# Rows and router logits from one product, and a probability mask by VectorE's minimum

**Profile.** The page is one execution under the profiler, slowest core; times in us unless marked ns, Lnnn a source line. Parts: engine busy times, 40 slices in busy tenths (PEclk is TensorE's granted clock), DMA queues, the critical chain, the costliest instruction groups (busy, mean ns, idle before and its releaser), DMA issues. The chain is left out here.

```text
span 2764.0 us, 33703 instructions
## 1 busy us (share of the span) xinstructions
PE 2310.9 (84%) x12546; PEld 1605.2 (58%) x12546; DVE 1297.5 (47%) x2316; ACT 877.4 (32%) x1693; POOL 627.2 (23%) x770
## 2 busy tenths in 40 slices
PE   4999979778776788699888966999888996699995
PEld 3444448446554466599866744555545665566664
DVE  4777633466653565775351233454424554322222
ACT  1455545332231422533143422333224222122221
POOL 4111020432333234331113742000013000122222
PEclk9999989788887689799978976999978996699998
DMA  3000000300000403000031330000000004411113
GB/s 81 1 1 2 1 31 1 29 1 1 1 1 1 125 3 99 9 1 1 1 120 33 102 103 5 1 1 1 1 12 26 1 1 162 149 35 33 33 29 110
DMA packets 48988, 93.08 MB, mean 34 GB/s; under 512 B 17938, under 2 KB 33310, under 8 KB 47040
## 3 DMA queue, kind: packets, MB, share of 16 engines
q1 hardware_dynamic: 30120, 55.52, 6.2%
q0 software_dynamic: 15456, 26.42, 4.0%
q10 hardware_dynamic: 3256, 9.00, 1.1%
HBM read 68.13 MB, written 22.78 MB: 33 GB/s over the span
## 5 line engine op out<-in xcount | busy, mean ns | idle before, releaser
L656 PE MATMUL m_ps<-m_w,m_xt 128*128 (+1 forms) x744 | 295.0, 538 | 0.3 <-issue 0.3
L1013 DVE TENSOR_TENSOR m_hid<-m_act_g,m_ps 128x229 f32<-128x229 f32 (+1 forms) x168 | 64.6, 384 | 366.6 <-ACT m_act_g L826 366.6
L656 PEld LDWEIGHTS m_ps<-m_w,m_xt 128*128 128x128 f32 (+1 forms) x744 | 135.3, 193 | 102.2 <-issue 87.1
L690 PE MATMUL m_ps<-m_w,m_ht 114*128 (+2 forms) x744 | 179.0, 381 | 2.1 <-ACT m_y L847 1.5
L3091 DVE TENSOR_REDUCE ta_mx<-ta_ps_s 128x2 f32<-128x1024 f32 x128 | 150.7, 1219 | 50.3 <-PE ta_ps_s L2934 50.2
L1811 PE MATMUL sb_ps<-sb_uh,s_abc 128*128 128x276 f32 x768 | 152.6, 295 | 5.9 <-POOL sb_ul L1917 5.9
L763 POOL DMA_INDIRECT s_y<-m_y,m_slot x84 | 83.0, 989 | 292.9 <-ACT m_y L847 292.9
L3049 ACT ACTIVATE ta_pt<-ta_ps_s 128x1024 f32<-128x1024 f32 x128 | 124.6, 1023 | 67.7 <-PE ta_ps_s L2950 66.9
L690 PEld LDWEIGHTS m_ps<-m_w,m_ht 114*128 114x128 f32 (+2 forms) x744 | 133.0, 190 | 18.4 <-issue 3.4
L1811 PEld LDWEIGHTS sb_ps<-sb_uh,s_abc 128*128 128x128 f32 x768 | 124.4, 192 | 7.2 <-POOL sb_ul L1917 3.9
L826 ACT ACTIVATE m_act_g<-m_ps 128x229 f32<-128x229 f32 (+2 forms) x186 | 65.4, 352 | 195.3 <-PE m_ps L656 195.3
(11 more groups left out here) (761 smaller groups left out, 5202.3 us busy)
## 6 DMA issues: line engine op xcount, KB each, us to landing
m_w<-in_m_w SPq DMA_DIRECT2D x8, 2144.0 KB, 9.1
m_w<-in_m_w SPq DMA_DIRECT2D x1, 5120.0 KB, 20.0
f_w<-in_f_w SPq DMA_DIRECT2D x27, 128.0 KB
tx_w<-in_L_txt_w SPq DMA_DIRECT2D x2, 1024.0 KB, 5.9
s_rows<-f_rows SPq DMA_DIRECT2D x2, 1008.0 KB
s_extra<-f_zero SPq DMA_DIRECT2D x1, 2016.0 KB
s_rows<-m_rows ACTq DMA_DIRECT2D x6, 336.0 KB
s_rows<-g_xn ACTq DMA_DIRECT2D x6, 336.0 KB
```

Source lines behind the costliest of these rows:

```text
L656: mm = nc.tensor.matmul(ps[0:n, u_bank(q, c), 0:2 * (f1 - f0)], xt[q % 2][:, k, 0:n], both[:, :, k, f0:f1], start=(k == 0), stop=(k == KD ...
L690: mm = nc.tensor.matmul(ps[0:n, Y_BANK, 0:D], ht[q % 2][0:FT[f], f, 0:n], of[0:FT[f], f * D:(f + 1) * D], start=(f == 0), stop=(f == NF - 1))
L1013: v.tensor_tensor(hid[q % 2][:, f0:f1], act_g[q % len(act_g)][:, f0:f1], ps[:, u_bank(q, c), f1 - f0:2 * (f1 - f0)], ALU.mult).then_inc(hi ...
```

**Old kernel.**

| | before |
|---|---|
| time, median of 3 runs | 2762.54 us (2761.4 to 2765.12) |
| profiled execution | 2765.85 us, span 2764.0 us |
| PE busy | 2310.9 us, 84% |
| PE weight load busy | 1605.2 us, 58% |
| DVE busy | 1297.5 us, 47% |
| ACT busy | 877.4 us, 32% |
| POOL busy | 627.2 us, 23% |
| mean granted TensorE clock | 0.883 of full |

**Reference program.**

```python
h = h + _L1_ffn_ref(_layernorm(h), ...)         # mixture, F = 192, with a shared expert
h = h + _L2_attn_ref(_layernorm(h), ...)        # 8 query heads of 32, one k and v head
...
h = h + _L3_ffn_ref(_layernorm(h), ...)         # mixture, F = 688

# the mixture's router
logits = x @ W_router                            # 8 experts
top_w, top_idx = top_k(f(logits), 2)
...
# L2 attention
wei = einsum('bqtd,bsd->bqts', q, k) * scale
wei = where(tril, wei, -inf)
out = einsum('bqts,bsd->bqtd', softmax(wei), v) @ Wp + bp
```

**Change tried.** In the mixtures one product per half of a tile has the identity (128 columns) and the centred router weights (8) as its moving operand, `both`, and gives rows and logits at once, the logits as two parts beside the rows in the tile's own bank. GpSimd places the identity in `both`. VectorE adds the two parts of the logits in groups of three tiles, after the statistics. No tile is turned before the router's weights are in. In the attention the mask products by key of the text are gone; VectorE takes, after the exp, the minimum of each diagonal block of `pt` with `cap` (0 where masked, 1e30 elsewhere), and the products with v wait for that.

```diff
@@ mixture, TensorE
-            for t in range(6):
-                turn_rows(t)
             pe.wait_ge(w_landed_r, 16)
             for k in range(KD):
                 mm = nc.tensor.matmul(ps[:, L_BANK, 256:256 + NE], g.avg[:], w_r[:, k, :], start=(k == 0),
                                       stop=(k == KD - 1))
             mm.then_inc(col_mean, 1)
             pe.wait_ge(w_centred, 1)
+            pe.wait_ge(eye_placed, KD)
             for t in range(RT):
                 if t >= 6:
                     pe.wait_ge(rows_ready, t - 5)
-                    turn_rows(t)
+                    pe.wait_ge(logits, t - 5)
                 for k in range(KD):
-                    mm = nc.tensor.matmul(ps[0:RN, L_BANK, t * NE:(t + 1) * NE], h_tiles[:, k, t, :],
-                                          w_c[:, k, :], start=(k == 0), stop=(k == KD - 1))
-            mm.then_inc(logits, 1)
+                    mm = nc.tensor.matmul(ps[0:RN, t % 6, k * (P + NE):(k + 1) * (P + NE)], h_tiles[:, k, t, :],
+                                          both[:, k, :], start=True, stop=True)
+                mm.then_inc(h_turned, 1)
@@ mixture, GpSimd
+            for k in range(KD):
+                nc.gpsimd.tensor_copy(turned_columns(k), g.ident[:]).then_inc(eye_placed, 1)
@@ mixture, VectorE
+            def take_logits(i):
+                lo, hi = groups[i]
+                n = hi - lo
+                at = ps[0:RN, lo % 6:lo % 6 + n]
+                chain.step(v.tensor_copy(parts_lg[:, lo:hi, :], at[:, :, 0:NE]))
+                v.tensor_tensor(parts_lg[:, lo:hi, :], parts_lg[:, lo:hi, :], at[:, :, NE + D:NE + D + NE],
+                                ALU.add).then_inc(logits, n)
+
             v.memset(ones[:], 1.0)
             v.memset(all_ones[:], 1.0)
-            statistics(0)
             dve.wait_ge(w_landed_r, 16)
             dve.wait_ge(col_mean, 1)
             for k in range(KD):
-                mean = v.tensor_tensor(w_c[:, k, :], w_r[:, k, :], ps[:, L_BANK, 256:256 + NE], ALU.subtract)
+                mean = v.tensor_tensor(logit_columns(k), w_r[:, k, :], ps[:, L_BANK, 256:256 + NE], ALU.subtract)
             mean.then_inc(w_centred, 1)
+            statistics(0)
+            take_logits(0)
...
             for i in range(len(groups)):
                 if i + 1 < len(groups):
                     statistics(i + 1)
+                    take_logits(i + 1)
                 reciprocals(i)
@@ attention, TensorE, scores by key
-                        by_key(o[:, :, c:c + T - t * P], b, I + t * P, I + (t + 1) * P, s, t * P, False)
-                        mm = masked(o[:, :, c:c + P], w.mask_k)
+                        by_key(o[:, :, c:c + T - t * P], b, I + t * P, I + (t + 1) * P, s, t * P, True)
@@ attention, TensorE, products with v
-                pe.wait_ge(act_took, by_act["P", m])
+                if j == 0:
+                    pe.wait_ge(act_took, by_act["P", m])
+                else:
+                    pe.wait_ge(masked_done, (NTL - 1) * s + j)
@@ attention, VectorE
+            chain.step(nc.vector.tensor_scalar(cap[:], w.mask_k[:].bitcast(F32), 0.0, BIG, ALU.is_ge, ALU.mult))
...
+            def mask_probabilities(i):
+                dve.wait_ge(act_took, by_act["P", i])
+                for c in (0, 2 * P) if of_unit(i)[1] == NTL - 1 else (0,):
+                    p = pt[:, i % 4, :, c:c + P]
+                    last = ve.tensor_tensor(p, p, cap[:].rearrange("p (a n) -> p a n", a=1).to_broadcast([P, 2, P]),
+                                            ALU.min)
+                last.then_inc(masked_done, 1)
...
+                if 0 <= i < UNITS and of_unit(i)[1] > 0:
+                    mask_probabilities(i)
                 if 0 <= i + LEAD < UNITS:
                     maxima(i + LEAD)
```

More of the change, by code:

```diff
@@ L387, in mixture @@
         w_r = sc.sb("w_r", [P, KD, NE])
-        w_c = sc.sb("w_c", [P, KD, NE])
+        both = sc.sb("both", [P, KD, P + NE])
+        parts_lg = sc.sb("parts_lg", [RN, RT, NE])
         bias = sc.sb("bias", [P, NE])
@@ L464, in mixture @@
         w_centred = sc.sem("w_centred")
+        eye_placed = sc.sem("eye_placed")
         h_turned = sc.sem("h_turned")
@@ L507, in mixture, with turned_columns, logit_columns, turned_row @@
         h_tiles = g.h[:].rearrange("p k (q t) -> p k t q", t=RT)
+        def turned_columns(k):
+            return both[:, k, NE:NE + P] if k == 0 else both[:, k, 0:P]
+        def logit_columns(k):
+            return both[:, k, 0:NE] if k == 0 else both[:, k, P:P + NE]
+        def turned_row(t):
+            return ps[0:RN, t % 6, NE:NE + D]
         def after(engine, semaphore, n):
@@ L788, in normalize @@
                 for t in range(lo, hi):
-                    nc.scalar.activation(rows[:, t if shared else t % 15, :], ps[0:RN, t % 6, 0:D], ACT.Identity,
+                    nc.scalar.activation(rows[:, t if shared else t % 15, :], turned_row(t), ACT.Identity,
                                          bias=nbias[:, t:t + 1], scale=rstd[:, t:t + 1]).then_inc(rows_ready, 1)
@@ L875, in statistics @@
                     dve.wait_ge(h_turned, t + 1)
-                    chain.step(v.bn_stats(stats[:, t, :], ps[0:RN, t % 6, 0:D]))
+                    chain.step(v.bn_stats(stats[:, t, :], turned_row(t)))
                 for t in range(lo, hi):
@@ L903, in _ @@
             dve.wait_ge(norm_ready, len(groups))
-            dve.wait_ge(logits, 1)
-            raw = ps[0:RN, L_BANK, 0:RT * NE].rearrange("p (t e) -> p t e", e=NE)
+            dve.wait_ge(logits, RT)
+            raw = parts_lg[:]
             by_token = rstd[:].rearrange("p (t a) -> p t a", a=1).to_broadcast([RN, RT, NE])
@@ L2231, in query_stream @@
         pt = sc.sb("pt", [P, 4, 2, T])
+        cap = sc.sb("cap", [P, P])
         pti = sc.sb("pti", [P, NH * I2])
@@ L2262, in query_stream @@
         wi_ready = sc.sem("wi_ready")
+        masked_done = sc.sem("masked_done")
         oi_took = sc.sem("oi_took")
@@ L2420, in scores_by_key @@
                         c = 0 if t < 3 else 2 * P
-                        by_key(o[:, :, c:c + T - t * P], b, I + t * P, I + (t + 1) * P, s, t * P, False)
-                        mm = masked(o[:, :, c:c + P], w.mask_k)
+                        mm = by_key(o[:, :, c:c + T - t * P], b, I + t * P, I + (t + 1) * P, s, t * P, True)
                 mm.then_inc(filled, 1)
```

**Forecast.** The prediction took TensorE to set the pace in the attention, and a serial loop to bound the mixtures. It summed -8 us in the attention and +6 us in both mixtures to -2 us: 2760 us, within 2750 to 2771 us.

**After the run.** Slower: a run takes 0.89% more time than it did.

| | before | after |
|---|---|---|
| time, median of 7 runs each | 2763.03 us (2760.13 to 2775.07) | 2787.07 us (2783.45 to 2801.22) |
| ratio | 1 | 1.0089, 95% interval 1.0072 to 1.0105 |
| profiled execution | 2765.85 us, span 2764.0 us | 2788.81 us, span 2787.0 us |
| PE busy | 2310.9 us, 12546 instructions | 2318.2 us, 12346 instructions |
| DVE busy | 1297.5 us | 1326.8 us |

The kernel is 0.89% slower, 24 us. TensorE has 200 instructions fewer and is busy 7 us longer, at a lower clock. That is already the outline of the cause.

A forecast was written before the change was run, and what follows sets the result against it.

The forecast's parts named there:

- 6 us more in the mixtures: Both mixtures together: 4 us more each, weighed down to 6 us because longer products might bring TensorE to full clock.
- 64 pairs of mask products hold its queue for 12 to 17 us: Attention: TensorE, busy 250.60 of 275 us, loses 128 mask products; a pair holds its queue some 0.18 to 0.27 us.
- I count on 8 us less: Attention: net gain after waits for VectorE's copy of the turned maxima eat part; 8 us, bounds 3 and 14.
- VectorE's minimum stands ahead of the copy that TensorE waits for: Attention: about 0.35 us more VectorE work per diagonal block ahead of that copy; where TensorE waits, gain half or nothing.
- the seventh tile comes 2.9 us later: Mixtures, serial loop: later tile start, about 0.4 us a group for the logits' steps; 4 us more a mixture.
- The longer products may bring TensorE to full clock in the mixtures: Mixtures: if the 136-column products bring full clock, half the product time goes and a mixture ends even.
- The strongest way to the other side: TensorE at half clock in both mixtures, +9 us, and attention's stalls eating all but 3 us: kernel takes 2769 us.

**Why the prediction was wrong.**

The prediction gave 2760 us (2750 to 2771 us), as the sum of 8 us less in the attention and 6 us more in the mixtures. The kernel took 2787.07 us, 24 us more than before. The main cause: with less to do in the attention, TensorE lost its full clock there, which fell from 1.00 to 0.88 of full in the mean. "The stream" is the time of fifteen of the attention's sixteen steps, in one traced execution of each kernel.

- **TensorE sets the pace in the attention, at full clock, and 64 pairs of mask products hold its queue for 12 to 17 us.** The first half held. The size can only be bracketed: with the attention's part of the change alone the stream took 270.2 us at a clock of 0.88, and with the up to 32 us taken off that the half clock cost (the missing 0.12 of the stream), at least 238 us are left against 249.7 us before, so the change is worth at most 12 us at full clock. With a useless filler in TensorE's pauses on both sides, which kept the clock at 0.98 and 1.00, the changed stream took 258.0 us and the unchanged one 258.8 us; less the 5 us that the one remaining fall cost at most, the change is worth up to 6 us there.
- **"I count on 8 us less" in the attention.** This is the step that failed, with its unspoken half: that the clock of 1.00, read from the kernel before, would stay when the work was taken away. It fell to 0.88. The stream took 269.1 instead of 249.7 us, the whole stage 361.5 instead of 341.2 us, where 8 us less had been counted on. That is the main cause of the outcome. With the attention's part alone the kernel was 13 us slower than before, by the medians. That the clock is the cause is shown by a kernel without the mask products and without VectorE's minimum, which has 128 products fewer than the kernel before and nothing more but one operation of 2.2 us on VectorE ahead of the stream, and took 2777.40 against 2764.49 us, with its stream at a clock of 0.90; and by useless products in the pauses, which brought the clock of the kernel with the attention's part alone back to 0.98 and its time from 2777.81 to 2769.72 us.
- **VectorE's minimum stands ahead of the copy that TensorE waits for, at about 0.35 us a block.** Right, 0.38 us a block where two come together, 0.43 us alone. Yet TensorE's waits in the stream grew only from 21.5 to 24.0 us. But with all mask products kept and the minimum added, the clock fell too (0.95) and the kernel took 2781.49 us, though TensorE's waits in the stream added up to only 24.8 us. That this queue could cost the clock as well was not seen.
- **In the mixtures the seventh tile comes 2.9 us later, the group takes 0.4 us more, 4 us more a mixture.** Right at the start of the mixtures: 2.8 us later, 5.27 against 4.78 us a group, and the first product of the slots (which needs the routes) stood 3.2 us later in the first mixture and 4.8 us in the second. At their ends 1.5 and 3.8 us were left in these traces. The first is within what unchanged code varies (286.7 to 291.8 us for that stretch in six traces with the old mixture, 293.3 and 288.2 us in the two with the new one); the second is outside it (450.8 to 453.8 us against 456.6 and 457.3 us). With the change in the mixtures alone the kernel took 2770.18 us, 5.7 us over its before by the medians and 3 us by the ratio, where 6 us had been weighed.
- **The longer products may bring TensorE to full clock in the mixtures, which would win the time back.** It came for a moment only: late in the first burst of 24 products the clock reached full (0.69 in the mean of 1391 to 1397 us). It fell again in the pause of 2.17 us behind them and stood at 0.50 from 1399 us on.
- **The strongest way to the other side** was named as half clock in the mixtures and longer stalls in the attention, 2769 us. TensorE did stay mostly at half clock in the mixtures (0.57 in the mean of 1391 to 1416 us), but they cost 3 to 6 us, not 9. The stalls didn't eat the gain; the clock did. The clock was weighed where it was low already, and only as something to win; that it could be lost where it was full had no place in the range.

The parts of the change add up to 16 to 19 of the 24 us, and the rest stays open. So does the question what decides a single fall.

The trace of before had a ground for doubt: pauses of 1.24 us for VectorE in a stream whose TensorE otherwise hardly rests. How near that stream was to the fall, none of its rows could say, as its clock was 1.00 throughout. In the kernel with only the mixtures changed, whose attention is that of before, the clock did fall once in the stream (0.99 in the mean), after the same 2.76 of 4 us of work at which it had stayed up in the trace of before.

**What to carry to other kernels.**



**What the hardware showed that I had not expected.**

- A kernel that does less on TensorE and no more anywhere else, but for one operation of 2.2 us on VectorE ahead of the stream, took 1.0044 times as long (1.0028 to 1.0061), with the granted clock at 0.90 instead of 1.00 in one stage.
- The fall needs no long rest. Around 1850 us the longest pause before it was 1.45 us. In the kernel before, a pause of 1.27 us stood in the same place, and the clock was 1.00 throughout the fifteen steps.
- In the first mixture's start, 24 products of 8 columns back to back, 5.33 us long, left the granted clock at 0.50 in the kernel before. In the kernel after, 24 products of 136 columns back to back, 5.58 us long, raised it (0.69 in the mean of 1391 to 1397 us), and after a pause of 2.17 us it was at 0.50 again. With the useless products in the kernel before, the 24 products of 8 columns of the second mixture began at a clock of 1.00, and it fell to 0.50 in their midst, though TensorE had no pause:

```profile
2312.50:2314.50 2.00, 1.99 (x10) 1.99 (x10) 1.69 (x8) 0.39 (x2) 0.00 (x0) 1.00 0.97 214
2314.50:2316.50 2.00, 2.00 (x11) 2.00 (x11) 0.00 (x0) 1.34 (x3) 0.00 (x0) 0.58 0.90 377
```
